# A fused attention and expert layer on eight cores: the first projection units in another order, a longer warm-up, and seven score banks filled by ScalarE

### Which function is being tuned?

```python
x = x + xattn(layernorm(x), ctx, Wq, Wk, Wv, Wo, q_norm_w, k_norm_w, ctx_pos, x_pos)
x = x + ffn(layernorm(x), gate_w, w1, w2, w3, sw1, sw2, sw3, expert_bias)

def xattn(xn, ctx, ...):              # x (2, 512, 512), ctx (2, 1024, 512); 16 heads of 128, 4 kv heads
    kv_in = concatenate([ctx, xn], axis=1)                       # 1536 keys
    q = rope(rms_norm(xn @ Wq.T, q_norm_w), x_pos)
    k = rope(rms_norm(kv_in @ Wk.T, k_norm_w), all_pos)
    v = kv_in @ Wv.T
    probs = softmax(q @ k.T / sqrt(128))                         # 4 query heads share a kv head
    return (probs @ v) @ Wo.T

def ffn(xn, ...):                     # 8 experts of hidden size 352, top 2 by sigmoid(gate) + bias
    routed = experts(xn * score)      # swiglu in bf16
    shared = silu(xn @ sw1.T) * (xn @ sw3.T) @ sw2.T
    return shared + routed
```

### Which lines change?

The first six units change from k0 k1 v0 v1 k2 k3 to k0 k1 k2 v0 v1 v2, and each gets a PSUM bank of its own. The three first value units are computed by weight chunk (chunk 0 of all three, then chunk 1, and so on) rather than one after the other, and the first key unit runs its three passes chunk by chunk too. The lists of the other engines and the order of the loads follow. The warm-up has 25 filling matmuls in place of 9. Positions, frequencies and norm weights come in one load in place of three. In the attention steps, seven banks are filled ahead of their scores by a ScalarE copy of the stored minus maximum, and the score matmuls accumulate on it, so that these steps have no `shift` matmul; one group's VectorE steps change from 2, 5, 6, 7, 8, 9 to 2, 3, 6, 7, 8, 9.

```diff
 PROJ = [
-    ("k", 0), ("k", 1), ("v", 0), ("v", 1), ("k", 2), ("k", 3), ("v", 2), ("v", 3), ("q", 0), ("v", 4), ("k", 4),
+    ("k", 0), ("k", 1), ("k", 2), ("v", 0), ("v", 1), ("v", 2), ("k", 3), ("v", 3), ("q", 0), ("v", 4), ("k", 4),
     ("k", 5), ("v", 5), ("k", 6), ("k", 7), ("v", 6), ("q", 1), ("k", 8), ("v", 7), ("q", 2), ("v", 8), ("k", 9),
     ("q", 3), ("k", 10), ("k", 11), ("v", 9), ("v", 10), ("v", 11),
 ]
+
+FIRST_BANKS = (4, 5, 0, 1, 2, 3)
+FIRST_TILES = 3
...
-WARM_UP = 9
+WARM_UP = 25
...
-VEC_SHIFT = ((5, 6, 7, 8, 10, 11), (2, 3, 4, 5, 6, 7, 8, 9, 11), (2, 3, 4, 5, 6, 7, 8, 9, 11), (2, 5, 6, 7, 8, 9))
+VEC_SHIFT = ((5, 6, 7, 8, 10, 11), (2, 3, 4, 5, 6, 7, 8, 9, 11), (2, 3, 4, 5, 6, 7, 8, 9, 11), (2, 3, 6, 7, 8, 9))
+ACT_SEEDS = ((9,), (10,), (10,), (4, 5, 10, 11))
 VEC_STEPS = tuple(g * KT + kt for g in range(KVH) for kt in VEC_SHIFT[g])
+ACT_STEPS = tuple(g * KT + kt for g in range(KVH) for kt in ACT_SEEDS[g])
 MAX_SPREAD = 10
+assert not any((s - RING) % KT == 0 or s in VEC_STEPS for s in ACT_STEPS)
...
+            n = PROJ.index((kind, i))
+            return banks[:, FIRST_BANKS[n]] if n < len(FIRST_BANKS) else ps_p[n % len(ps_p)]
...
-                sp.dma_start(posi[:, :], pos).then_inc(const_loaded, 16)
-                sp.dma_start(invf[:, :], inv_freq).then_inc(const_loaded, 16)
                 load_c(1)
-                sp.dma_start(nw[:, :, 0, :], normw).then_inc(nw_loaded, 16)
-                for c in range(DC):
+                sp.dma_start(small_in[:, :], small_inputs).then_inc(const_loaded, 16)
+                load_c(2)
+                for c in range(2):
                     sp.dma_start(wraw[1][:, c], wv[:, c]).then_inc(wv_loaded[c], 16)
                 sp.dma_start(xres[:, :], x[:, 0]).then_inc(x_loaded[0], 16)
+                for c in range(2, DC):
+                    sp.dma_start(wraw[1][:, c], wv[:, c]).then_inc(wv_loaded[c], 16)
                 sp.dma_start(idt[:, :], ident).then_inc(idt_loaded, 16)
-                load_c(2)
                 load_wq(0)
...
                     ps, weights = bank("k", 0), wkv[:, 0]
                     high, low = st[:, SLOT[0], 0], st[:, SLOT[0], 1]
                     pe.wait_ge(st_high, 1)
+                    pe.wait_ge(st_low, 1)
                     for c in range(DC):
                         pe.wait_ge(w_high, c + 1)
                         pe.matmul(ps, high[:, c], weights[:, 0, c], start=(c == 0), stop=False)
-                    pe.wait_ge(st_low, 1)
-                    for c in range(DC):
                         pe.matmul(ps, low[:, c], weights[:, 0, c], start=False, stop=False)
                         pe.wait_ge(w_low, c + 1)
                         mm = pe.matmul(ps, high[:, c], weights[:, 1, c], start=False, stop=(c == DC - 1))
                     mm.then_inc(unit_mm, 1)
 
+                def first_values(c):
+
+                    weights = wkv[:, 1]
+                    for i in range(FIRST_TILES):
+                        ps, high, low = bank("v", i), st[:, SLOT[i], 0], st[:, SLOT[i], 1]
+                        pe.wait_ge(w_high, DC + c + 1)
+                        pe.matmul(ps, high[:, c], weights[:, 0, c], start=(c == 0), stop=False)
+                        pe.matmul(ps, low[:, c], weights[:, 0, c], start=False, stop=False)
+                        pe.wait_ge(wv_low[c % 2], c // 2 + 1)
+                        mm = pe.matmul(ps, high[:, c], weights[:, 1, c], start=False, stop=(c == DC - 1))
+                        if c == DC - 1:
+                            mm.then_inc(v_mm, 1)
+
                 def turn(kind, i):
                     u = UNIT[kind, i]
+                    if u < 2:
+                        pe.wait_ge(v_low, u + 2)
...
+                    seeded = s in ACT_STEPS
+                    if seeded:
+                        pe.wait_ge(act_seeded, ACT_STEPS.index(s) + 1)
                     keys = slice(kt * P, (kt + 1) * P)
-                    pe.matmul(ps_s[s % RING], kh[:, g, keys], q[:, g, 0], start=True, stop=False)
-                    pe.matmul(ps_s[s % RING], kl[:, g, keys], q[:, g, 0], start=False, stop=False)
-                    mm = pe.matmul(ps_s[s % RING], kh[:, g, keys], q[:, g, 1], start=False, stop=s in VEC_STEPS)
-                    if s in VEC_STEPS:
+                    pe.matmul(ps_s[s % RING], kh[:, g, keys], q[:, g, 0], start=not seeded, stop=False,
+                              skip_group_check=seeded)
+                    pe.matmul(ps_s[s % RING], kl[:, g, keys], q[:, g, 0], start=False, stop=False,
+                              skip_group_check=seeded)
+                    mm = pe.matmul(ps_s[s % RING], kh[:, g, keys], q[:, g, 1], start=False,
+                                   stop=seeded or s in VEC_STEPS, skip_group_check=seeded)
+                    if seeded or s in VEC_STEPS:
                         mm.then_inc(s_mm, 1)
 
                 def shift(s):
 
                     g = s // KT
-                    if s in VEC_STEPS:
+                    if s in VEC_STEPS or s in ACT_STEPS:
...
-                    (project, "k", 1), (project, "v", 0), (project, "v", 1), (turn_x, 0), (project, "k", 2),
-                    (project, "k", 3), (project, "v", 2), (turn_x, 1), (turn, "k", 0), (turn, "k", 1),
-                    (project, "v", 3), (project, "q", 0), (project, "v", 4), (project, "k", 4), (project, "k", 5),
+                    (project, "k", 1), (project, "k", 2), (first_values, 0), (first_values, 1), (first_values, 2),
+                    (turn_x, 0), (first_values, 3), (project, "k", 3), (project, "v", 3),
+                    (turn, "k", 0), (turn, "k", 1), (project, "q", 0), (turn_x, 1), (project, "v", 4), (project, "k", 4), (project, "k", 5),
...
-                    (key_weights_high, 3), (high, 1), (value_weights_high, 0), (value_weights_high, 1),
-                    (value_weights_high, 2), (value_weights_high, 3), (squares, "k", 0), (sines, 0),
-                    (squares, "k", 1), (normed, "k", 0), (high, 2), (normed, "k", 1), (value_high, 0), (high, 3),
-                    (value_high, 1), (high, 4), (squares, "k", 2), (squares, "k", 3), (normed, "k", 2), (sines, 1),
-                    (value_high, 2), (normed, "k", 3), (high, 5), (turned_high, "k", 0), (turned_high, "k", 1),
+                    (key_weights_high, 3), (high, 1), (squares, "k", 0), (high, 2), (value_weights_high, 0),
+                    (squares, "k", 1), (value_weights_high, 1), (normed, "k", 0), (sines, 0),
+                    (value_weights_high, 2), (squares, "k", 2), (normed, "k", 1), (value_weights_high, 3), (high, 3),
+                    (value_high, 0), (high, 4), (value_high, 1), (value_high, 2), (normed, "k", 2), (squares, "k", 3),
+                    (sines, 1), (normed, "k", 3), (high, 5), (turned_high, "k", 0), (turned_high, "k", 1),
...
+                    if s + RING in ACT_STEPS:
+
+                        act.wait_ge(ph_done, s + 1)
+                        copy(ps_s[s % RING], lowered_by[(s + RING) // KT]).then_inc(act_seeded, 1)
...
-                    (value_weights_low, 1), (value_weights_low, 3), (rms, "k", 0), (rsqrt, 0), (rms, "k", 1),
-                    (key_tables, 0), (direct, "k", 0), (key_tables, 1), (rsqrt, 1), (direct, "k", 1), (rms, "k", 2),
-                    (rms, "k", 3), (rsqrt, 2), (key_tables, 2), (direct, "k", 2), (key_tables, 3), (query_tables,),
+                    (rms, "k", 0), (value_weights_low, 1), (rms, "k", 1), (key_tables, 0), (direct, "k", 0),
+                    (rsqrt, 0), (value_weights_low, 3), (key_tables, 1), (direct, "k", 1), (rms, "k", 2),
+                    (rms, "k", 3), (key_tables, 2), (rsqrt, 1), (direct, "k", 2), (rsqrt, 2), (key_tables, 3), (query_tables,),
...
-                    (angles, 0, 0, 3), (low, 1), (angles, 0, 3, 4), (value_weights_low, 0), (angles, 0, 4, 6),
-                    (value_weights_low, 2), (angles, 0, 6, 7), (statistics, 0), (angles, 0, 7, 8), (angles, 1, 0, 2),
-                    (cosines, 0), (angles, 1, 2, 4), (normalise_x, 0), (angles, 1, 4, 6), (low, 2), (rotate, "k", 0),
-                    (statistics, 1), (low, 3), (join, "k", 0), (value_low, 0), (rotate, "k", 1), (value_low, 1),
-                    (low, 4), (join, "k", 1), (angles, 1, 6, 7), (angles, 1, 7, 8), (normalise_x, 1),
-                    (angles, 2, 0, 1), (statistics, 2), (cosines, 1), (value_low, 2), (angles, 2, 1, 2),
-                    (normalise_x, 2), (rotate, "k", 2), (low, 5), (value_low, 3), (join, "k", 2),
+                    (low, 1), (angles, 0, 0, 3), (low, 2), (angles, 0, 3, 4), (value_weights_low, 0), (angles, 0, 4, 8),
+                    (angles, 1, 0, 2), (cosines, 0), (value_weights_low, 2), (statistics, 0), (angles, 1, 2, 3),
+                    (rotate, "k", 0), (normalise_x, 0), (angles, 1, 3, 6), (join, "k", 0), (rotate, "k", 1),
+                    (low, 3), (value_low, 0), (low, 4), (value_low, 1), (join, "k", 1), (value_low, 2),
```

(55 more changed lines are left out.)

### What does the profiler show before the change?

One profiled execution on the slowest core, in us unless ns is written; L12 is line 12 of the kernel. 1 busy time (PEld: TensorE's weight loads), 2 busy tenths in 40 slices (PEclk: granted clock), 3 DMA queues, 4 the chain that ended last, 5 costly groups with the idle time before them and its releaser, 6 DMA issues.

```text
span 236.2 us, 3536 instructions; the slowest of 8 cores (233.9 to 236.4 us)
## 1 busy us (share of the span) xinstructions
PE 227.3 (96%) x1023; PEld 169.4 (72%) x1023; DVE 176.5 (75%) x305; ACT 147.1 (62%) x421; POOL 148.3 (63%) x154
## 2 busy tenths in 40 slices
PE   7499999999999999999999999999999999999995
PEld 4178886888686858876777876777777767678663
DVE  1379899936959896897899899969994487383422
ACT  4356874686865777767665855584559666554540
POOL 1047979736976758644978898688767998510000
PEclk9999999999999999999999999999999999999999
DMA  5999711620050000002999999948999870000001
GB/s 145 179 276 266 253 44 42 182 89 3 1 178 0 0 3 0 0 0 89 266 305 205 153 150 169 183 154 111 143 156 216 173 118 3 0 0 3 0 1 44
DMA packets 6914, 25.41 MB, mean 108 GB/s; under 512 B 1392, under 2 KB 2032, under 8 KB 4976
## 3 DMA queue, kind: packets, MB, share of 16 engines
q1 hardware_dynamic: 5744, 16.54, 23.9%
q0 software_dynamic: 1152, 8.65, 23.9%
HBM read 33.58 MB, written 0.26 MB: 143 GB/s over the span
## 4 chain that ended last, share of the span: by engine, by line
PE 89%; DMA 3%; DVE 2%; ACT 1%; issue 1%; POOL 1%; SPq 1%; DVEq 0%; ACTq 0%
PE banks L502 9%; PE banks L506 9%; PE banks L509 9%; PE banks L493 6%; PE banks L569 5%; PE banks L632 5%; PE banks L663 4%; PE banks L629 4%; PE banks L593 4%; PE banks L591 4%; PE banks L630 4%; PE banks L592 4%; PE banks L766 4%; DMA kv_plain<-in_wk 3%; PE banks L540 3%; PE banks L819 2%
## 5 line engine op out<-in xcount | busy, mean ns | idle before, releaser
L1148 POOL TENSOR_TENSOR work<-work_plain,work 128x512 fp32r<-128x512 f32 x48 | 61.5, 1292 | 22.1 <-ACT work L971 16.1
L968 ACT ACTIVATE work_plain<-banks 128x512 f32<-128x512 f32 x48 | 28.9, 602 | 32.1 <-DVE banks L1372 28.4
L1299 DVE TENSOR_REDUCE mx<-banks 128x1 f32<-128x512 f32 (+1 forms) x48 | 31.7, 684 | 6.6 <-PE banks L569 6.5
L971 ACT ACTIVATE work<-banks 128x512 fp32r<-128x512 f32 x48 | 29.0, 603 | 0.0
L1081 POOL TENSOR_TENSOR work_plain<-work_plain 128x512 f32<-128x512 f32 x16 | 23.6, 1475 | 7.6 <-issue 5.3
L1365 DVE TENSOR_TENSOR banks<-banks,work_plain 128x512 f32<-128x512 f32 x39 | 26.9, 690 | 0.7 <-ACT work_plain L968 0.3
L502 PE MATMUL banks<-work 128*128 128x512 f32 x92 | 27.3, 415 | 0.0
L506 PE MATMUL banks<-work 128*128 128x512 f32 x92 | 25.2, 390 | 0.0
L509 PE MATMUL banks<-work 128*128 128x512 f32 x92 | 25.2, 390 | 0.0
L1072 POOL TENSOR_TENSOR rr<-sse,mhalf 128x4 f32<-128x4 f32 x16 | 18.3, 1142 | 10.8 <-ACT sse L889 10.8
L886 ACT ACTIVATE work_plain<-banks 128x128 f32<-128x128 f32 x64 | 17.0, 288 | 12.6 <-PE banks L493 7.1
(11 more groups left out here) (165 smaller groups left out, 498.6 us busy)
## 6 DMA issues: line engine op xcount, KB each, us to landing
kv<-in_wexp POOLq DMA_DIRECT2D x5, 1088.0 KB, 16.8
work_plain<-in_wq SPq DMA_DIRECT2D x4, 1024.0 KB, 8.8
work_plain<-in_wo SPq DMA_DIRECT2D x4, 1024.0 KB, 12.1
q_plain<-in_ctxt SPq DMA_DIRECT2D x8, 256.0 KB, 3.7
work_plain<-in_sw SPq DMA_DIRECT2D x1, 1536.0 KB, 12.3
work<-in_wexp POOLq DMA_DIRECT2D x1, 1088.0 KB, 15.0
kv_plain<-in_wk SPq DMA_DIRECT2D x4, 256.0 KB, 6.5
kv_plain<-in_wv SPq DMA_DIRECT2D x4, 256.0 KB, 9.1
```

The costliest lines, as they stand in the source:

```text
L968: act.activation(p[:, s % RING], ps_s[s % RING], ACT.Exp, scale=SCALE).then_inc(p_done, 1)
L971: act.activation(ph[:, s % RING], ps_s[s % RING], ACT.Exp, scale=SCALE).then_inc(ph_done, 1)
L1148: pool.tensor_tensor(pl[:, s % RING], p[:, s % RING], ph[:, s % RING].bitcast(F32), ALU.subtract)\
L1299: dve.tensor_reduce(mx[:, g % 2, heads[0]:heads[1], c:c + 1].rearrange("p h a -> p (h a)"), ps_m[max_bank(j)][:, 0:count * n].rearrange("p ...
```

### How long did it take before?

| what | value |
|---|---|
| time before, median of 3 (lowest to highest) | 239.14 us (238.74 to 239.38) |
| profiled execution: its own time | 239.18 us |
| span of the eight cores in it | 233.9 to 236.4 us |
| TensorE matmul busy (share of the span) | 227.3 us (96%) |
| VectorE, ScalarE, GpSimd busy | 176.5, 147.1, 148.3 us |
| chain that ended last | TensorE 89%, DMA 3%, VectorE 2% |
| mean granted TensorE clock, core 1 and core 2 | 1.000 and 0.986 (spans 233.9 and 236.4 us) |

### Faster or slower?

The kernel now needs 0.79% more time.

The changed kernel takes 241.36 us (median; the kernel before beside it 238.94 us). The ratio is 1.0079, 95% interval 1.0049 to 1.0110: by the ratio it is slower by about 1.9 us, by the two medians by 2.4 us.

What follows compares the result with a forecast made beforehand. It took TensorE, hardly pausing from 12 us, as the bound: its start and its number of matmuls count. 3.0 - 0.7 + 1.7 - 0.5 = 3.5 us saved gave 235.6 us, range 233.4 to 238.4.

Steps and rivals of the forecast that it cites:

- the second key unit begin 3.0 us earlier: Kernel start: 25 fillings and chunk-by-chunk passes end the first unit near 13.0 us at full clock, saving 3.0 us.
- small waits for the chain of work through VectorE: First stage: with TensorE 3 us earlier, small waits on the side chain lose about 0.7 us.
- the value weights would not be waited for: First stage: value weights arrive one context tile later but are wanted later too, so no wait.
- seven shift matmuls less would bring 1.7 us: Attention: seven fewer shift matmuls, 0.25 us each, save 1.7 us.
- the copies cost 0.5 us: Attention: 0.62 us ScalarE copies replace the shift matmuls; 0.5 us is taken off for banks that come free later.
- The way to the other side: First 35 us: side lists lag TensorE, 3.0 us return as waits, copies hold banks; about 242 us; slower 0.08.

### Why was the prediction wrong?

The main cause of the slower time is the new first stage: the order of the first units, with the lists of the side engines and the loads that go with it. With this stage alone put back, and the long warm-up and the filled banks kept, the kernel took 237.89 us, 0.9963 of the time before, where the whole change took 1.0079: the stage costs 2.8 us. It does so by five waits of TensorE for VectorE and ScalarE between 25 and 61 us, 5.7 us on the slowest core, where the kernel before waited 0.3 us. VectorE's list, from the first cosines to the third, takes 32.7 to 32.9 us on all eight cores with the new stage, and 27.7 to 27.8 us on all eight with the old stage and an equally early start of TensorE.

Step by step:

- That the long warm-up and the interleaved passes would have the second key unit begin 3.0 us earlier, at the full clock, was right on the slowest cores, where it begins at 15.99 us before and 12.93 us after, with a granted clock of 1.00 from 12 to 16 us where it had been 0.50. But cores differ: before, one began at 12.13 us already and had nothing to win. With the 25 fillings alone on the old order the kernel took 238.32 us, 0.9978 of before, since TensorE then waited on some cores for value weights and for normalised x; a core with early data there had a span of 232.2 us.
- That small waits for the chain of work through VectorE would eat about 0.7 us of it was the step that failed: on the slowest core 6.5 us were lost there. The prediction saw that this chain was as long as TensorE's work (the wait of 0.26 us for normalised x), and still counted most of the 3 us as won, as if the other engines moved along. With the new order of their lists they did not: from the second key unit to the first scores the stage took 87.1 to 88.8 us before and 92.3 to 93.8 us after. The earlier start of 3.06 us was lost, and 3.4 us more.
- What the traces show of the reason: of the 5.0 us by which VectorE's list takes longer, 2.4 us are idle time, 0.8 us the statistics of one x tile that moved into the stretch, and the rest instructions that take longer while GpSimd runs a large one (1.80 us for a rotation that takes 0.68 us). With the angle reduction of ten key tiles cut to one column, which took 3.6 us off VectorE's instructions there and 2.7 us in the kernel before, the changed kernel became 1.4 us faster by the ratios and the kernel before not at all. With the steps for x moved forward in the lists, the waits for x went, two others of 1.1 and 0.9 us came, and the kernel took 241.73 us (one run). So the first stage as a whole is the cause that was shown. Which of its parts starts the lag stays open: that it is passed on through VectorE, GpSimd and ScalarE, and that the longer instructions are a part of it, is read from the rows and not isolated by a run.
- That the value weights would not be waited for was right for TensorE alone: ScalarE waited for them, on the slowest core until 16.5 us, and that core needed 1.5 us more for the stage than the best. That the one made the other is not shown by a run.
- That seven shift matmuls less would bring 1.7 us, and the copies cost 0.5 us, was mis-sized. In the first three groups of heads the matmul left out saved its 0.23 us for two steps; then the value pass waited for GpSimd's low part. From the first scores to the end the kernel after is 0 to 0.4 us faster, where 1.2 us were counted. With the filled banks alone, the kernel before took 0.9954 of its time, a gain of 0.6 to 1.6 us, of which the traces explain 0.1 to 0.4 us.
- The way to the other side that the prediction named, lists that fall behind TensorE in the first 35 us, is what happened, up to 61 us; its other half, banks held up by the copies, is not. That its 242 us lie near the 241.36 us measured is luck: the lists cost 6.5 us on the slowest core where it gave them 3.0 us, and the copies brought no loss.

### What carries over to other kernels?

A TensorE that is 96% busy doesn't prove that its work sets the time: if a small wait for another engine's list shows beside it, a faster start of TensorE is worth only what that list can follow. Here the old lists followed it where the data came early, and the new ones did not. Before such lists are reordered, add up the other engines' work over the stretch, with how much longer their instructions get beside another engine's, and look at what each list stands behind while it waits for data. A removed matmul counts where TensorE's next wait is for TensorE itself; where it is for another engine's regular beat, the time comes back as a wait within a step or two, as it did for three of the seven removed here.

### What was not expected of the hardware?

A VectorE instruction that begins just behind a GpSimd instruction of 1.3 us is longer by 0.9 to 1.1 us (1.80 for 0.68 us, 1.49 for 0.54 us), and the profile counts all of it as busy. In the changed kernel's first stage VectorE lost 4.1 us as idle time and over 5 us in instructions longer than the shortest of their kind, so the idle column alone shows less than half. Among eight cores that run the same program, the first chunk of value weights landed between 11.5 and 16.5 us in one execution, and VectorE's list still took the same time on all eight, to 0.2 us.
